# Order of the small units in a fused expert, attention, expert kernel, and where its copies and its table are done

### Which function is being tuned?

```python
def ffn(x, router_w, router_b, expert_w, expert_b):     # 8 experts, top 1
    logits = x @ router_w + router_b
    probs = softmax(logits)
    gate, idx = max(probs), argmax(probs)
    return gate * (x @ expert_w[idx] + expert_b[idx])

def attn(x, w_qkv, w_proj, b_proj):    # 16 heads of 64, blocks of 128 queries
    # a query sees keys at a distance of at most 128, inside its sequence
    q, k, v = split(x @ w_qkv)
    return softmax(mask(q @ k.T / 8)) @ v @ w_proj + b_proj

x = x + 0.5 * ffn(layernorm(x), ...)
x = x + attn(layernorm(x), ...)
x = x + 0.5 * ffn(layernorm(x), ...)
```

### What does the change do?

- The small units go ahead of "qk" in the first half of a step; t2, t3 and lg come one step later, rk two, and the parts of the second routing and its scatters move with them. There is one step more.
- On VectorE the statistics of the first LayerNorm move from the residual to the next step, those of the second one step later, and routing parts go to other places in the steps.
- The table goes to one row by a matmul with the identity and a copy by VectorE; before, by two DMAs.
- The copies of expert weights and biases are issued at every third page, before at every page for the first 18; the two halves of the QK weights are loaded after 24 and 44 pages are done, before at once.
- The second loads of expert weights are issued by SP, before by GpSimd. The first three pages of the second stage are asked for ahead of the loads of the meta data (token and gate of each row), before behind them.

```diff
-U0, U1 = -20, 4 * NBLK + 27
+U0, U1 = -20, 4 * NBLK + 28
...
         old = u - TURN
         if 0 <= old < 4 * NBLK:
             out.append((u, 0, "t", (old, 0)))
+        for kind, at in (("t2", -17), ("t3", 12)):
+            if (u - at) % 4 == 0 and 0 <= (u - at) // 4 < NBLK:
+                out.append((u, 0, kind, ((u - at) // 4, 0)))
+        if (u - 31) % 16 == 0 and 0 <= (u - 31) // 16 < NBAT:
+            out.append((u, 0, "rk", (NBAT + (u - 31) // 16, 0)))
+        if (u - 14) % 4 == 0 and 0 <= (u - 14) // 4 < NBLK:
+            out.append((u, 0, "lg", ((u - 14) // 4, 0)))
         if 0 <= g < NBLK // 2:
             out.append((u, 0, "qk", (g, j)))
-        for kind, at in (("t2", -18), ("t3", 11)):
-            if (u - at) % 4 == 0 and 0 <= (u - at) // 4 < NBLK:
-                out.append((u, 1, kind, ((u - at) // 4, 0)))
-        if (u - 29) % 16 == 0 and 0 <= (u - 29) // 16 < NBAT:
-            out.append((u, 1, "rk", (NBAT + (u - 29) // 16, 0)))
-        if (u - 13) % 4 == 0 and 0 <= (u - 13) // 4 < NBLK:
-            out.append((u, 1, "lg", ((u - 13) // 4, 0)))
         if 0 <= old < 4 * NBLK:
             out.append((u, 1, "t", (old, 1)))
         if 0 <= g < NBLK // 2 and j in (1, 2, 5, 6):
...
-    [(26, "P"), (27, "P"), (28, "P"), (28, "X"), (28, "Y"), (30, "P"), (31, "P"), (32, "P"), (32, "X"), (32, "Y"),
-     (33, "P"), (33, "X"), (33, "Y"), (34, "P"), (35, "P"), (36, "P"), (36, "X")])}
+    [(27, "P"), (28, "P"), (29, "P"), (29, "Y"), (30, "P"), (32, "P"), (33, "P"), (33, "Y"), (34, "P"), (34, "X"),
+     (34, "Y"), (35, "P"), (36, "P"), (37, "P"), (37, "Y"), (38, "P"), (38, "X")])}
...
-        q.landed(k.s_tab[2 * c + 1:2 * c + 2], 0)
+        q.wait_ge(k.s_te, c + 1)
+        q.wait_ge(k.s_e, 16 * NBLK * c)
+        t.matmul(k.ps[0:1, 0:128], k.tabcol[:, c:c + 1], k.cb[:, 256:384], start=True, stop=True).then_inc(k.s_tr, 1)
+        q.wait_ge(k.s_tab, c + 1)
...
-                for j in range(16):
-                    q.wait_ge(k.s_wk[j], 16 * (c + 1))
+                for j in range(16 * (c == 0)):
+                    q.wait_ge(k.s_wk[j], 16)
+                if c:
+                    q.wait_ge(k.s_wl, 256)
...
+        q.wait_ge(k.s_tr, c + 1)
+        v.tensor_copy(k.tabrow[0:1, c, :], k.ps[0:1, 0:128]).then_inc(k.s_tab, 1)
...
-    def first_residual(b, u):
+    def first_residual(b):
         q.landed(k.s_g, b)
         q.landed(k.s_xb, b)
         q.landed(k.s_x2o, b - 8)
         v.scalar_tensor_tensor(k.x1[:, b % 8, :], k.ysg[:, b % 2, :], k.gate[:, 0, b:b + 1], k.xb[:, b % 2, :],
                                op0=ALU.mult, op1=ALU.add).then_inc(k.s_x1, 1)
-        route_part(u, "X")
-        v.drain()
-        stats(1, b, k.x1[:, b % 8, :], u)
 
     def evict(i):
...
-        if (u - 9) % 4 == 0 and 0 <= (u - 9) // 4 < NBLK:
+        if u % 4 == 1:
+            b = (u + 19) // 4
+            if 0 <= b < NBLK:
+                v.drain()
+                stats(1, b, k.x1[:, b % 8, :], u)
+            elif route_part(u, "Y"):
+                v.drain()
+        if u % 4 == 2:
+            b = (u - 10) // 4
             route_part(u, "X")
             v.drain()
-            stats(2, (u - 9) // 4, k.x1[:, (u - 9) // 4 % 8, :], u)
-        elif u % 4 == 1:
-            alone(u)
+            if 0 <= b < NBLK:
+                stats(2, b, k.x1[:, b % 8, :], u)
+            elif route_part(u, "Y"):
+                v.drain()
         if 0 <= u < 4 * NBLK:
             row_min(u, 1)
         evict_all(u, 1, False)
         if (u + 20) % 4 == 0 and 0 <= (u + 20) // 4 < NBLK:
-            first_residual((u + 20) // 4, u)
-        elif u % 4 == 0:
-            alone(u)
-        if (u + 19) % 4 == 0 and 0 <= (u + 19) // 4 < NBLK:
-            b = (u + 19) // 4
+            first_residual((u + 20) // 4)
+        if (u + 18) % 4 == 0 and 0 <= (u + 18) // 4 < NBLK:
+            b = (u + 18) // 4
             if b >= 2:
                 unit_done(q, k, "t2", (b - 2, 0))
             norm(1, b, k.xn2[:, b % 2, :], k.x1[:, b % 8, :])
-        if (u - 10) % 4 == 0 and 0 <= (u - 10) // 4 < NBLK:
-            b = (u - 10) // 4
+        if (u - 11) % 4 == 0 and 0 <= (u - 11) // 4 < NBLK:
+            b = (u - 11) // 4
             q.landed(k.s_sc[1], b - 8)
             if b >= 8:
                 unit_done(q, k, "t3", (b - 8, 0))
...
-        if (u + 20) % 4 == 0 and 0 <= (u + 20) // 4 < NBLK:
-            ln_inv(1, (u + 20) // 4)
-        if (u - 9) % 4 == 0 and 0 <= (u - 9) // 4 < NBLK:
-            ln_inv(2, (u - 9) // 4)
+        if (u + 19) % 4 == 0 and 0 <= (u + 19) // 4 < NBLK:
+            ln_inv(1, (u + 19) // 4)
+        if (u - 10) % 4 == 0 and 0 <= (u - 10) // 4 < NBLK:
+            ln_inv(2, (u - 10) // 4)
...
+    q.wait_ge(k.s_xl, 24)
     p.dma_start(k.wqk[:, :, 0:DM], k.wqkv_d[:, :, 0:DM]).then_inc(k.s_wb[0], 16)
+    q.wait_ge(k.s_xl, 44)
     p.dma_start(k.wqk[:, :, DM:2 * DM], k.wqkv_d[:, :, DM:2 * DM]).then_inc(k.s_wb[1], 16)
     q.wait_ge(k.s_xl, NPAGE)
-    for j in range(18):
-        q.landed(k.s_wc[j:j + 1], 0)
+    q.wait_ge(k.s_wc, 16 * 18)
     q.landed_upto(k.s_ys, NPAGE)
...
-        if (u + 18) % 4 == 0 and 0 <= (u + 18) // 4 < NBLK:
-            add_bproj((u + 18) // 4)
+        if (u + 17) % 4 == 0 and 0 <= (u + 17) // 4 < NBLK:
+            add_bproj((u + 17) // 4)
...
+    def weights_again(js):
+        for j in js:
+            y.dma_start(k.wk[1][j][:, :], k.wkc_d[j]).then_inc(k.s_wl, 16)
+
...
+    for i in range(NPAGE):
+        page(0, i)
+        j = i // 3
+        if i % 3 == 2 and j < 16:
+            q.wait_ge(k.s_wk[j], 16)
+            y.dma_start(k.wkc_d[j], k.wk[0][j][:, :]).then_inc(k.s_wc, 16)
+        elif i % 3 == 2 and j < 18:
+            q.wait_ge(k.s_eb[j - 16], 16)
+            y.dma_start(k.ebc_d[j - 16], k.eb[0][j - 16][:, :]).then_inc(k.s_wc, 16)
+
...
+        if (u - 10) % 4 == 0 and 0 <= (u - 10) // 4 < NBLK:
+            store_x2((u - 10) // 4)
         if u == 4 * NBLK - 12:
             unit_done(q, k, "qk", (NBLK // 2 - 1, 7))
             weights_again((0, 1, 2, 3, 4, 12, 13, 14, 15))
...
+                y.dma_start(k.eb[1][j][:, :], k.ebc_d[j]).then_inc(k.s_el, 16)
...
+    for i in range(3):
+        page(1, i)
...
-    def table(c):
-        q.wait_ge(k.s_te, c + 1)
-        y.dma_start(k.tab_d[c, :], k.tabcol[:, c:c + 1]).then_inc(k.s_tab[2 * c], 16)
-        q.landed(k.s_tab[2 * c:2 * c + 1], 0)
-        y.dma_start(k.tabrow[0:1, c, :], k.tab_d[c:c + 1, :]).then_inc(k.s_tab[2 * c + 1], 16)
-
...
-        if i < 16:
-            q.wait_ge(k.s_wk[i], 16)
-            y.dma_start(k.wkc_d[i], k.wk[0][i][:, :]).then_inc(k.s_wc[i], 16)
-        elif i < 18:
-            q.wait_ge(k.s_eb[i - 16], 16)
-            y.dma_start(k.ebc_d[i - 16], k.eb[0][i - 16][:, :]).then_inc(k.s_wc[i], 16)
-
...
-    table(1)
-    q.landed_upto(k.s_sc[1], NBLK)
-    q.landed_upto(k.s_x2o, NBLK)
-    q.wait_ge(k.s_u, len(UNITS))
     q.landed_upto(k.s_ms, NBLK)
     for g, (a, b) in enumerate(GROUPS):
         y.dma_start(k.mt[:, a:b, :],
                     k.meta_d[128 * a:128 * b, :].rearrange("(n p) c -> p n c", p=128)).then_inc(k.s_mt[g], 16)
-    for i in range(NPAGE):
+    for i in range(3, NPAGE):
         page(1, i)
     q.landed_upto(k.s_y, NPAGE)
 
```

More of the change, by code:

```diff
@@ L169, in build_nc @@
     k.ebc_d = nc.dram_tensor("ebc", [2, 128, NE * 512], BF16, kind="ExternalOutput").ap()
-    k.tab_d = nc.dram_tensor("tab", [2, 128], U32, kind="ExternalOutput").ap()
     held = []
@@ L198, in build_nc @@
     k.gate = sb("gate", [128, 2, NBLK], F32)
-    k.tabcol = sb("tabcol", [128, 2], U32)
+    k.tabcol = sb("tabcol", [128, 2], BF16)
     k.tabrow = sb("tabrow", [1, 2, 128], U32)
@@ L297, in build_nc @@
     k.s_wk = sems("expert_w", 16)
+    k.s_wl = sem("expert_w_again")
+    k.s_el = sem("expert_bias_again")
     k.s_wb = sems("attn_w", 4)
@@ L306, in build_nc @@
     k.s_ys = sems("ys_out", 3)
-    k.s_tab = sems("tab", 4)
+    k.s_tr = sem("table_turned")
+    k.s_tab = sem("table_row")
     k.s_g = sems("ysg_in", 2)
@@ L314, in build_nc @@
     k.s_mt = sems("meta_in", 3)
-    k.s_wc = sems("expert_copy", 18)
+    k.s_wc = sem("expert_copy")
     k.s_x2g = sems("x2_gathered", 4)
@@ L859, in evict_all @@
                 evict(i)
[L861 to L865, removed]
     for i in range(5):
@@ L883, in vector_program @@
     q.landed(k.s_eb[1:2], 0)
-    q.landed(k.s_tab[1:2], 0)
+    q.wait_ge(k.s_tab, 1)
     for i in range(NPAGE):
@@ L923, in vector_program @@
     table(1)
-    q.wait_ge(k.s_eb[0], 32)
-    q.wait_ge(k.s_eb[1], 32)
-    q.landed(k.s_tab[3:4], 0)
+    q.wait_ge(k.s_el, 32)
+    q.wait_ge(k.s_tab, 2)
     tokens(0)
@@ L1053, in scalar_program @@
             evict_pv(u - LAG)
-        if (u - 28) % 16 == 0 and 0 <= (u - 28) // 16 < NBAT:
-            router_exp(NBAT + (u - 28) // 16)
+        if (u - 29) % 16 == 0 and 0 <= (u - 29) // 16 < NBAT:
+            router_exp(NBAT + (u - 29) // 16)
     for i in range(NPAGE):
```

(124 more changed lines are left out.)

### What did one profiled run look like?

The page is one execution under the profiler, slowest core; times in us unless marked ns, Lnnn a source line. Parts: engine busy times, 40 slices in busy tenths (PEclk is TensorE's granted clock), DMA queues, the critical chain, the costliest instruction groups (busy, mean ns, idle before and its releaser), DMA issues.

```text
span 2794.1 us, 65096 instructions; the slowest of 8 cores (2738.5 to 2794.1 us)
## 1 busy us (share of the span) xinstructions
PE 2277.3 (82%) x20784; PEld 1423.4 (51%) x20784; DVE 1781.9 (64%) x3828; ACT 1294.4 (46%) x3375; POOL 1154.0 (41%) x1532
## 2 busy tenths in 40 slices
PE   1333379996999899989999989899999999639998
PEld 1222135553666565556556656566556656414554
DVE  2666223333677777777777777777778777626775
ACT  4777112221555555555555555555555555302221
POOL 0322100002444545445455455454554554535554
PEclk9999999997999999999999999999999999769999
DMA  7999895446111102111111111111111111757886
GB/s 174 253 264 250 177 303 165 135 134 158 39 47 32 62 32 59 42 54 47 47 47 59 37 59 47 47 54 44 58 47 47 47 39 63 245 118 239 270 273 210
DMA packets 113286, 315.94 MB, mean 113 GB/s; under 512 B 24578, under 2 KB 24964, under 8 KB 105924
## 3 DMA queue, kind: packets, MB, share of 16 engines
q0 software_dynamic: 42048, 152.68, 20.3%
q1 hardware_dynamic: 60692, 140.48, 16.2%
q10 hardware_dynamic: 10224, 18.62, 1.8%
HBM read 214.08 MB, written 125.18 MB: 121 GB/s over the span
## 4 chain that ended last, share of the span: by engine, by line
PE 57%; DMA 11%; DVE 10%; issue 6%; ACT 6%; DVEq 6%; another core or an unknown queue 1%; POOL 1%; ACTq 1%; SPq 0%; POOLq 0%
PE PS L452 15%; PE PS L528 11%; PE PS L534 8%; PE PS L541 4%; DMA xa<-x 4%; PE PS L488 4%; DMA xpg<-xs 4%; PE PT L503 4%; PE PS L480 3%; PE PS L556 3%; ACT p L979 2%; DVE mv L610 2%; DVE x L811 2%; PE PT L430 2%; DVEq L614 2%
## 5 line engine op out<-in xcount | busy, mean ns | idle before, releaser
L1105 POOL TENSOR_SCALAR p<-p,rec 128x384 bf16<-128x384 bf16 (+1 forms) x1024 | 579.9, 582 | 701.3 <-DVE rec L803 699.2
L979 ACT ACTIVATE p<-PS,nmin 128x384 bf16<-128x384 f32 (+1 forms) x1024 | 572.1, 564 | 548.4 <-DVE nmin L796 540.1
L796 DVE TENSOR_REDUCE nmin<-PS 128x2 f32<-128x768 f32 (+1 forms) x512 | 471.2, 920 | 352.4 <-PE PS L488 334.6
L528 PE MATMUL PS<-xnT,wqk 128*128 128x256 bf16 x4096 | 490.6, 273 | 1.1 <-DVE xnT L832 1.1
L528 PEld LDWEIGHTS PS<-xnT,wqk 128*128 128x128 bf16 x4096 | 391.2, 98 | 45.2 <-issue 1.8
L534 PE MATMUL PS<-wv,xnT 128*128 128x512 bf16 x1024 | 266.1, 407 | 76.0 <-ACT kT L997 55.7
L503 PE MATMUL PT<-cb_sb,p 128*128 128x128 bf16 x2944 | 251.3, 221 | 51.6 <-DVE pT L826 22.3
L826 DVE COPY pT<-PT 128x768 bf16<-128x768 bf16 (+1 forms) x512 | 271.8, 531 | 5.9 <-PE PT L503 5.0
L452 PE MATMUL PS<-wl,xlT 128*128 x1136 | 263.4, 386 | 10.2 <-DVE yo L789 8.9
L452 PE MATMUL PS<-wk,xsT 128*128 x1136 | 264.0, 387 | 1.0 <-issue 1.0
L1082 POOL DMA_INDIRECT ysg<-ys,slot x64 | 65.8, 1028 | 468.4 <-DMA ys<-yst 328.3
(11 more groups left out here) (115 smaller groups left out, 3348.3 us busy)
## 6 DMA issues: line engine op xcount, KB each, us to landing
xa<-x SPq DMA_DIRECT2D x64, 512.0 KB
xb<-x SPq DMA_DIRECT2D x64, 512.0 KB
xpg<-xs SPq DMA_DIRECT2D x71, 256.0 KB
ys<-yst ACTq DMA_DIRECT2D x71, 256.0 KB, 2.4
xlg<-xs SPq DMA_DIRECT2D x71, 256.0 KB
wk<-ew POOLq DMA_DIRECT2D x16, 1024.0 KB, 19.3
wkc<-wk SPq DMA_DIRECT2D x16, 1024.0 KB, 19.9
x<-x SPq DMA_DIRECT2D x64, 256.0 KB, 3.4
```

The costliest lines, as they stand in the source:

```text
L528: m = t.matmul(bank(k, out, 256 * a, 256), k.wqk[:, kk, 128 * (f0 + a):128 * (f0 + a + 1)], k.xnT[:, g % 2, kk, :], start=(kk == 0), stop= ...
L796: v.tensor_reduce(k.nmin[:, u % 4, 2 * pair:2 * pair + 2], bass.AP(k.ps, 1024 * pair, [[4096, 128], [512, 2], [1, w]]), axis=AX.X, op=ALU. ...
L979: a.activation(k.p[:, u % 4, w * h:w * (h + 1)], bank(k, h, 0, w), AF.Exp, bias=k.nmin[:, u % 4, h:h + 1], scale=-1.0, accum_out=k.sums[:, ...
L1105: m = p.tensor_scalar(x, x, k.rec[:, u % 4, h:h + 1], 1.0, op0=ALU.mult, op1=ALU.mult)
```

### What were the times without the change?

| | before |
|---|---|
| time, median of 3 runs (lowest to highest) | 2835.11 us (2804.1 to 3044.22) |
| profiled execution, time and span of the slowest core | 2795.66 us, 2794.1 us |
| spans of the 8 cores | 2738.5 to 2794.1 us |
| PE busy | 2277.3 us (82%) |
| DVE busy | 1781.9 us (64%) |
| ACT busy | 1294.4 us (46%) |
| POOL busy | 1154.0 us (41%) |
| PE busy in 280 to 420 us | 71.91 of 140 us |
| PE busy in 1260 to 1400 us | 128.25 of 140 us |
| PE busy in 2380 to 2520 us | 72.41 of 140 us |
| granted TensorE clock, mean over the span | 0.962 |

### What did the forecast say?

TensorE was taken to set the pace in most of attention; 45 us (attention), 40 (first expert stage) and 3 (handover) make 88 less than 2835, some 2745, leaned lower to 2735 us; range 2680 to 2800.

### Faster or slower?

The edit saved 4.9% of the run time.

The changed kernel takes 2695.28 us (median; 2679.23 to 2755.21) against 2832.64 us for the kernel before in the same comparison: a ratio of 0.9507, 95% interval 0.9368 to 0.9646. The forecast was 2735 us. The profiled execution took 2688.89 us, its slowest core 2687.3 us.

A forecast was written before the change was run, and what follows sets the result against it.

The forecast's parts named there:

- V's waits for the key tile go when the small units go ahead of QK: Attention: V would get a bank VectorE emptied earlier, not QK's; 41.7 us of waits between 1200 and 2000 us.
- Of 91 us at stake, half, 45 us, is gained: Attention: 41.7 us of key tile waits are about 91 us over the roughly 1750 us phase; half counted, 45 less.
- ScalarE's work stays as it is: Attention: with ScalarE's work unchanged and the ring still three deep, only half the 91 us was counted on.
- Expert stage 1, 40 us less by fewer copies among the page loads: Start of first expert stage: page waits fall from 57.4 to perhaps 17 us, 40 us less, QK weights also later.
- The handover, 3 us less: Handover to second expert stage: pages asked for ahead of meta data save 2.56 us of queue; sum 3 less.
- The way to the slower side, QK on the projection's bank, 173 us: Attention: QK reuses the projection's bank, emptied last by VectorE, costing 173 us, kernel about 2920; slower by over 2% 0.06.

### Why was the prediction right, and where it was off?

The time came out inside the forecast's range, near its fast end, but the part of the forecast that mattered most named the wrong cause, and two errors of opposite sign nearly met. In attention the forecast was a gain of 45 us, from the new order of the small units. Attention fell by 85 us. The new order did not bring this: with the small units put back behind QK in the changed kernel, all else kept, attention took 1620 us and not 1672, and the kernel 2642.87 us. So the other parts of the change gained 138 us (1757 to 1620), and the new order cost 52 of them. That the sum still came near is luck.

The main cause of the gain: before, TensorE's V unit often waited for a PSUM bank that still held a key tile, because ScalarE copied the tile late. It was late because VectorE did the LayerNorm's statistics in the step of the residual, ahead of the row minimum of the next scores. ScalarE, which goes through its program in order, waited for the statistics (2.24 us in one step, 117.1 us in 1400 us) and in 36 of 51 such steps then again for the row minimum, before it came to the key tile. The experiments took two parts of the change back, on the kernel with the small units behind QK: with the router logits' unit put back between the key tile and V, so that V has the key tile's bank again, attention went from 1620 to 1625 us; with the statistics put back in the residual's step too, to 1718, and the whole kernel from 2645.05 to 2739.05 us. So the shared bank costs little while the copy comes in time. The statistics alone put back were run only with the small units ahead of QK, where V does not have the key tile's bank: 1674 us against 1672. That both are needed for the loss thus rests on kernels that differ in the order too.

- *V's waits for the key tile go when the small units go ahead of QK, since V then takes a bank that VectorE emptied earlier.* The waits went: V's idle time in front of its matmuls fell from 73.9 us to 0.0. But they are gone too with the small units behind QK, once the router logits stand in another step. And put ahead of QK alone, in the kernel before, the small units left the time as it was (2843.78 us, ratio 1.0014), because QK then waited 60.3 us for the bank of the projection.
- *Of 91 us at stake, half, 45 us, is gained.* The factor of one half had no row behind it. In the slowest core's phase 54 us of idle time went, and 25.5 us of TensorE's busy time, a term that the sum did not have: behind some of its waits V's matmuls ran at the lower clock (3.57 us for eight against 1.89), 22 us in all. Against this stand new waits of QK for ScalarE's copy of V, 41.5 us, which the sum did not have either.
- *ScalarE's work stays as it is.* Its work did; its waiting did not, and the forecast had not looked at it. The row of 117.1 us for statistics was in the trace. The places of VectorE's statistics, the part of the change that mattered most, have no term in the sum.
- *Expert stage 1, 40 us less by fewer copies among the page loads.* Page waits fell from 57.4 to 14.9 us, near the 17 expected. Of the 57.4 us, 28.4 stood ahead of the stage's first matmul, so the 40 us are to be compared with the stage and the start before it together: 29 and 9 us, 38 in all. The 9 us are less sure: the start took 315 to 326 us in the profiles of the kernels with the new start and 325 to 331 in the three with the old one, and ahead of the first page TensorE now waits 7.2 us for the table's column. The cause is open in part: with the copies at every page alone put back the stage took 293 us, with the QK weights at once alone 288, against 288 and 316. Most of the loss needs more than one of them, and no kernel had both back.
- *The handover, 3 us less.* It was 13 us less, so this term was too small. The forecast counted the 2.56 us of the queue and took the page's 11.82 us and the scatter's 11.19 as about fixed. After, TensorE waited 23.2 us between the ranks and the first page (8.4 for the table's column, 14.8 for the page), not 42.4. Moving the reloads back to GpSimd changed nothing here (39.4 us against 40.6). Whether the pages asked for earlier, the table by matmul or the later ranks gave the rest is open.
- *Nothing was said of expert stage 2*, which took 12 us more in the profile. It varies: in the kernel of before with the new order alone, all of the old handover in it, the stage took 277 us on some cores and 315 on others in one profile. It is not shown to be of the change, and its cause stays open.
- *The way to the slower side, QK on the projection's bank, 173 us.* It is real, though smaller, and cancelled the gain in the kernel before with the new order alone: 60.3 us in about 1500 us. It did not come in the changed kernel, because the router logits, behind which QK got the bank of a projection late in VectorE's program, stand in another step.

What stays open: of the 138 us, 99 are told by the statistics and the router logits (1718 to 1620). The other 39 belong to the steps of the second LayerNorm, of the other small units, and of the routing parts, which were not tried one by one. The router logits a step later alone gave none of it: attention took 1756 us, as VectorE then kept the ranks waiting (34.3 us). A kernel with the logarithm alone moved out of ScalarE's way was not run either; by the 36 of 51 steps above it should gain little.

### What carries over to other kernels?

When an engine waits for a copy out of a ring of banks, ask first why the copy is late: look at what its engine was waiting for just before, however small that instruction is, and then at the next wait behind it. Here the row of ScalarE's wait for statistics, 117.1 us, pointed at the right step, but behind it the row minimum came from the same busy VectorE, so what had to move was the statistics and not only the tiny instruction that waited for them. Reordering units in a ring changes who shares a bank with whom for every unit, so check the new partner of each, and try a many-part change with each part undone: here the part that it was named for cost 52 us of the phase.

### What did the runs show of the hardware?

Short waits can cost more than themselves: waits of 0.50, 1.00 and 0.85 us in one step were followed by V matmuls of 3.57 instead of 1.89 us, with a granted clock of 0.67 in that stretch, and the phase's clock rose from 0.97 to 0.99 once such waits were gone. They need not: of 72 groups of V matmuls behind a wait, 18 were slow in the kernel before. With the router logits and the statistics put back, small units behind QK, V waited 38.1 us for key tiles, and 2 of 112 groups were slow. With the copies at every page two cores, both of one die, kept a granted clock of 0.81 over 80 us in which TensorE waited for nothing, and their expert stage took 329 and 330 us and not 289 to 294; the other two cores of that die had 1.00. What held the clock of the two down no run shows.
